# Weights prepared one stage earlier, and a new order of VectorE's products, in a graph, mixer and expert layer

### What is the reference?

```python
x = x + gnn(xn, edge_attr_8, edge_attr_4, ...) + mix(xn)   # xn = layernorm(x); x is 6250 x 256, 206250 edges
x = x + ffn(layernorm(x))
# gnn, the part that matters here: y = projected rows (es, ev are the rows of y at dst), w = mlp(edge_attr)
m0a = wA * es * sh0
m0b = wD * einsum('eud,ed->eu', ev, sh1) * INV_SQRT3
m1a = wB[:, :, None] * es[:, :, None] * sh1[:, None, :]
m1b = wC[:, :, None] * ev * sh0[:, :, None]
ns, nv = segment_sum(concat(m0a, m0b), src), segment_sum(concat(m1a, m1b), src)
dn = rsqrt(max(deg, 1)); out = (ns, nv) * dn @ (w2_s, w2_v) / sqrt(128) + self-connection, then RMS norm by g_s, g_v
# mix: its output is rescaled row by row: expmap0 and projection, after + b_res
# ffn: one pair of experts of eight, routed by the mean row: gelu(x @ W1 + b1) @ W2 + b2, weighted, + x, layer norm
```

### Which lines change?

Five things are done. The gathering stage's SyncE waits for the offsets table alone ahead of its first loads. `w_node2` is loaded, rearranged and scaled in the gathering stage, and the root and reciprocal of the degree are taken there. The tail's SyncE then loads the router's weights under another semaphore. The two experts' weights are loaded at the end of the tail, as soon as the picks are written, and the layer norm's rows ahead of them. In the gathering loop, `top` moves one step later, between the one-hot matrices, and `raised` and `vectors` change places; GpSimd's wait for its buffer counts six products instead of five.

```diff
@@ phase_gather
+    w2 = e.w2 = ar.take(4, P)
+    offs_ld, w2_ld = S("offsets_ld"), e.part_ld[0]
-    mix_t, x_t, bres = ar.take(D), ar.take(D), ar.take(D)
-    junk = ar.take(D // 2).bitcast(BF16)
+    mix_t, x_t, bres = ar.take(D), big.take(D), ar.take(D)
+    junk = lane.bitcast(BF16)
 # SyncE
-            for n, table in enumerate((offs, here, ahead, behind, to)):
-                sp.dma_start(table[0:1], e.plan_d[n:n + 1]).then_inc(pl_ld, 16)
+            sp.dma_start(offs[0:1], e.plan_d[0:1]).then_inc(offs_ld, 16)
+            for n, table in enumerate((here, ahead, behind, to)):
+                sp.dma_start(table[0:1], e.plan_d[n + 1:n + 2]).then_inc(pl_ld, 16)
...
-            sp.wait_ge(pl_ld, PLAN * 16 + 16)
+            sp.wait_ge(offs_ld, 16)
...
+                if g == 0 and isinstance(u, int) and u == 0:          # finish
+                    sp.dma_start(w2, io["w_node2"]).then_inc(w2_ld, 16)
...
+                if g == 0:                                            # middle
+                    sp.wait_ge(w2_ld, 16 + 16)
+                    sp.dma_start(w2[64:128, 0, 64:128], io["w_node2"][64:128, 2, 64:128]).then_inc(w2_ld, 16)
+                    sp.dma_start(w2[0:64, 3, 64:128], io["w_node2"][0:64, 1, 0:64]).then_inc(w2_ld, 16)
+                    sp.dma_start(w2[:, 1], io["w_node2"][:, 2]).then_inc(w2_ld, 16)
+                    sp.dma_start(w2[:, 2], io["w_node2"][:, 1]).then_inc(w2_ld, 16)
 # GpSimd
-                free(pool, prod, 6 * (s + 1 - TP) - 1)
+                free(pool, prod, 6 * (s + 1 - TP))
 # VectorE (its wait, ScalarE's and TensorE's for pl_ld: PLAN * 16 + 16 becomes PLAN * 16)
+                    link(dve.reciprocal(dn, dn))                      # middle
...
+                    dve.wait_ge(w2_ld, 16 + 16 * 5)                   # join, u == 0
+                    dve.tensor_scalar(w2, w2, float(128 ** -0.5 / 8), None, ALU.mult).then_inc(w2_rdy, 1)
...
+                    dve.tensor_scalar(w2[64:128, 3], w2[64:128, 3], INV_SQRT3, None, ALU.mult).then_inc(w2_rdy, 1)
...
-            ring_steps(dve, finish, middle, join, (dot1, 1), (sources(0), 0), (dot2, 1), (sources(1), 0), (dot3, 1), (factor, 0), (vectors(0), 0),
-                       (raised(0), 0), (top, 0), (vectors(1), 0), (raised(1), 0))
+            ring_steps(dve, finish, middle, join, (dot1, 1), (sources(0), 0), (top, 1), (dot2, 1), (sources(1), 0),
+                       (dot3, 1), (factor, 0), (raised(0), 0), (vectors(0), 0), (raised(1), 0), (vectors(1), 0))
 # ScalarE
+                    act.activation(dn, e.deg[:], ACT.Sqrt).then_inc(gam_a, 1)   # middle
@@ phase_tail
+def expert_weights(ar):
+    return ar.take(2, 2, FF), ar.take(2, 4, D), ar.take(2, 4), ar.take(2, D), ar.take(D), ar.take(D)
...
-    w2 = ar.take(4, P)
+    f1, f2, fb1, fb2, lng, lnb = expert_weights(ar)
+    w2, dn = e.w2, e.dn
...
-            sp.dma_start(w2, io["w_node2"]).then_inc(w_ld, 16)        # and its four parts, after a wait
...
+            sp.dma_start(lng, io["ln_g"].broadcast_to([P, D])).then_inc(f_ld, 16)     # after the last row loads
+            sp.dma_start(lnb, io["ln_b"].broadcast_to([P, D])).then_inc(f_ld, 16)
+            sp.wait_ge(v, B0 + 34)
+            chosen = [sp.value_load(e.pick[0:1, n:n + 1], min_val=0, max_val=NE - 1) for n in range(2)]
+            for n, ex in enumerate(chosen):
+                sp.dma_start(f1[:, n], io["ffn1"][bass.ds(ex, 1)].rearrange("o (k p) f -> p (o k) f", p=P)
+                             ).then_inc(f1_ld, 16)
...
-            dve.wait_ge(a, 1)
-            link(dve.reciprocal(dn, dn))
-            dve.wait_ge(w_ld, 16 + 16 * 5)
-            scale = float(128 ** -0.5 / 8)
-            dve.tensor_scalar(w2, w2, scale, None, ALU.mult).then_inc(w_rdy, 1)
-            dve.wait_ge(w_rdy, 1)
-            dve.tensor_scalar(w2[64:128, 3], w2[64:128, 3], INV_SQRT3, None, ALU.mult).then_inc(w_rdy, 1)
...
-            act.activation(dn, e.deg[:], ACT.Sqrt, bias=0.0).then_inc(a, 1)
@@ phase_experts
-            chosen = [sp.value_load(...) for n in range(2)]           # and the loads that follow it
```

More of the change, by code:

```diff
@@ L172, in setup @@
     e.C = e.sb("region_c", [P, 2 * NP])
-    e.arena = Arena(e.sb("scratch", [P, 14300]), 14300)
+    e.arena = Arena(e.sb("scratch", [P, 14304]), 14304)
     e.ident = e.sb("ident", [P, P])
@@ L1199, in phase_gather @@
     y = [big.take(TP, D) for _ in range(TP)]
+    w2 = e.w2 = ar.take(4, P)
     ident = e.ident
     S = e.sem
+    offs_ld, w2_ld = S("offsets_ld"), e.part_ld[0]
+    w2_rdy = e.w2_rdy = S("w2_ready")
     pl_ld, ln_i, consts = S("plan_ld"), S("lane_iota"), S("zeros_and_lane")
@@ L1209, in phase_gather @@
     io = e.io
-    mix_t, x_t, bres = ar.take(D), ar.take(D), ar.take(D)
-    junk = ar.take(D // 2).bitcast(BF16)
-    nf2, o2, gam, dl, th = (e.stat[:, k] for k in (3, 9, 10, 6, 7))
+    mix_t, x_t, bres = ar.take(D), big.take(D), ar.take(D)
+    junk = lane.bitcast(BF16)
+    nf2, o2, gam, dl, th, dn = (e.stat[:, k] for k in (3, 9, 10, 6, 7, 0))
+    e.dn = dn
     ft_ld, ft, ft_sq, ft_st, gam_v, gam_a = (S(n) for n in (
@@ L1285, in _ @@
             dve.wait_ge(consts, 2)
-            dve.wait_ge(pl_ld, PLAN * 16 + 16)
+            dve.wait_ge(pl_ld, PLAN * 16)
             def sources(h):
@@ L1367, in middle @@
                 if g == 1:
-                    dve.wait_ge(gam_a, 2)
+                    dve.wait_ge(gam_a, 3)
                     link(dve.tensor_scalar(nf2, nf2, MIN_NORM, None, ALU.max))
                     link(dve.reciprocal(dl, nf2))
+                    link(dve.reciprocal(dn, dn))
                 if g == 3:
-                    dve.wait_ge(gam_a, 3)
+                    dve.wait_ge(gam_a, 4)
                     link(dve.tensor_scalar(th, th, MAXN, None, ALU.min))
@@ L1376, in join @@
             def join(u, g):
+                if g == 0 and isinstance(u, int) and u == 0:
+                    dve.wait_ge(w2_ld, 16 + 16 * 5)
+                    dve.tensor_scalar(w2, w2, float(128 ** -0.5 / 8), None, ALU.mult).then_inc(w2_rdy, 1)
+                if g == 1 and isinstance(u, int) and u == 0:
+                    dve.wait_ge(w2_rdy, 1)
+                    dve.tensor_scalar(w2[64:128, 3], w2[64:128, 3], INV_SQRT3, None, ALU.mult).then_inc(w2_rdy, 1)
                 if g == 2:
-                    dve.wait_ge(gam_v, 7)
+                    dve.wait_ge(gam_v, 8)
                     dve.wait_ge(ft_ld, 32 * u + (16 * NT + 32))
@@ L1387, in _ @@
             link(dve.tensor_scalar(gam, gam, ATANH_MAXN, 1.0, ALU.mult, ALU.min))
-            ring_steps(dve, finish, middle, join, (dot1, 1), (sources(0), 0), (dot2, 1), (sources(1), 0), (dot3, 1), (factor, 0), (vectors(0), 0),
-                       (raised(0), 0), (top, 0), (vectors(1), 0), (raised(1), 0))
+            ring_steps(dve, finish, middle, join, (dot1, 1), (sources(0), 0), (top, 1), (dot2, 1), (sources(1), 0),
+                       (dot3, 1), (factor, 0), (raised(0), 0), (vectors(0), 0), (raised(1), 0), (vectors(1), 0))
         @block.scalar
         def _(act):
-            act.wait_ge(pl_ld, PLAN * 16 + 16)
+            act.wait_ge(pl_ld, PLAN * 16)
             def dot(it, k):
@@ L1450, in _ @@
                 clear(e.banks[k]).then_inc(cleared, 1)
-            pe.wait_ge(pl_ld, PLAN * 16 + 16)
+            pe.wait_ge(pl_ld, PLAN * 16)
             def window(it, k):
@@ L1478, in phase_tail @@
     ar.reset()
-    w2 = ar.take(4, P)
+    f1, f2, fb1, fb2, lng, lnb = expert_weights(ar)
+    w2, dn = e.w2, e.dn
     own = ar.take(G7, D)
     aggT = ar.take(2, 512)
-    dn = ar.take(NT)
     junk = ar.take(D).bitcast(BF16).rearrange("p (k d) -> p k d", k=2)
@@ L1499, in phase_tail @@
     xc = e.C[:, :].rearrange("p (c n) -> p c n", c=2)
-    w_rdy, v, a, p, c_rdy = (S(n) for n in ("w2_ready", "route_vec", "route_act", "route_pe", "route_const"))
+    w_rdy = e.w2_rdy
+    f_ld, f1_ld = e.part_ld[2:4]
+    v, a, p, c_rdy = (S(n) for n in ("route_vec", "route_act", "route_pe", "route_const"))
     own_ld, OWN0 = e.stored, 32 * (NT // G7)
     x_ld, X0, NX = e.conv_st, 16 * (N // 512 + 1), NCH
-    w_ld, r_ld = e.part_ld[0:2]
+    br_ld, r_ld = e.part_ld[0:2]
     t_done, aT, prod, g_rdy, sq, roots, norms = (S(n) for n in (
@@ L1509, in phase_tail @@
     b_t, b_r, b_x, b_sum = (e.banks[n:n + 2] for n in (0, 2, 4, 6))
-    B0 = 1
+    B0 = 0
     with nc.Block() as block:
@@ L1526, in _ @@
                 load_own(i)
[L1527 to L1533, removed]
+            sp.dma_start(wr, io["wr"].rearrange("(k p) n -> p k n", p=P)).then_inc(br_ld, 16)
+            sp.dma_start(br[0:1], io["br"]).then_inc(br_ld, 16)
             for i in range(NT):
@@ L1539, in _ @@
                     load_own(i + G7)
+            sp.dma_start(lng, io["ln_g"].broadcast_to([P, D])).then_inc(f_ld, 16)
[5 more added lines that the diff above has]
+                             ).then_inc(f1_ld, 16)
+            for n, ex in enumerate(chosen):
```

(20 more changed lines are left out.)

### What does the profiler show before the change?

How to read it: one execution, slowest core, us unless ns; L and a number is a source line. 1 busy time by engine, 2 the same in 40 slices (tenths; PEclk the granted TensorE clock), 3 DMA queues, 4 the chain that set the end, 5 groups by cost and what they waited for, 6 DMA issues and landing times. The chain is left out here.

```text
span 4841.4 us, 107094 instructions
## 1 busy us (share of the span) xinstructions
PE 4165.7 (86%) x16332; PEld 2294.3 (47%) x16333; DVE 3775.9 (78%) x9505; ACT 3255.1 (67%) x10357; POOL 3329.7 (69%) x3494
## 2 busy tenths in 40 slices
PE   4888989878888888858888888888888888888998
PEld 3676555566666666623333332233323233336566
DVE  8766666688888888858888888888888888878123
ACT  5455333368888888637887877777777777768222
POOL 4777777777777777767777777777777777752500
PEclk9999999999999999979999999999999999999999
DMA  4444444444444444347777777777777777753000
GB/s 135 134 156 157 151 149 149 148 139 138 137 136 135 137 138 137 127 139 218 221 222 218 223 220 219 220 220 228 227 226 226 225 224 224 223 168 99 31 17 27
DMA packets 525166, 807.21 MB, mean 167 GB/s; under 512 B 168839, under 2 KB 297991, under 8 KB 525068
## 3 DMA queue, kind: packets, MB, share of 16 engines
q0 software_dynamic: 159744, 441.38, 28.9%
q1 hardware_dynamic: 365324, 364.73, 25.7%
HBM read 530.89 MB, written 274.87 MB: 166 GB/s over the span
## 5 line engine op out<-in xcount | busy, mean ns | idle before, releaser
L1275 POOL DMA_INDIRECT region_c<-y_d,scratch x1712 | 1665.7, 973 | 541.2 <-issue 407.8
L536 POOL DMA_INDIRECT sorted_d<-scratch x1616 | 1562.3, 967 | 550.6 <-issue 496.2
L1465 PE MATMUL ring<-region_c,scratch 128*128 128x512 f32 x3424 | 1707.3, 621 | 269.3 <-DVE region_c L1357 267.3
L1042 PE MATMUL ring<-scratch 128*128 128x256 f32 x3232 | 884.1, 400 | 184.8 <-DVE scratch L627 100.2
L1465 PEld LDWEIGHTS ring<-region_c,scratch 128*128 128x128 f32 x3424 | 584.1, 190 | 901.4 <-issue 901.4
L1402 ACT ACTIVATE bank<-region_c,scratch 128x64 f32<-128x64 f32 x3424 | 958.8, 303 | 26.6 <-DMA region_c<-y_d,scratch 25.1
L1411 ACT ACTIVATE acc<-ring x857 | 508.3, 593 | 455.7 <-ACT acc L1411 219.1
L1042 PEld LDWEIGHTS ring<-scratch 128*128 128x128 f32 x3232 | 580.1, 193 | 438.0 <-DVE scratch L627 151.8
L1402 ACT ACTIVATE scratch<-region_c,scratch 128x64 f32<-128x64 f32 x1712 | 574.1, 335 | 0.0
L1320 DVE TENSOR_TENSOR region_c<-region_c,scratch 128x384 f32<-128x384 f32 x856 | 471.8, 551 | 0.0
L1334 DVE TENSOR_TENSOR region_c<-bank,scratch 128x384 f32<-128x384 f32 x856 | 470.5, 550 | 0.0
(11 more groups left out here) (307 smaller groups left out, 6362.9 us busy)
## 6 DMA issues: line engine op xcount, KB each, us to landing
scratch<-sorted_d SPq DMA_DIRECT2D x856, 262.0 KB
region_c<-y_d,scratch POOLq DMA_INDIRECT x1712
sorted_d<-scratch POOLq DMA_INDIRECT x1616
region_c<-conv_d SPq DMA_DIRECT2D x49, 384.0 KB
conv_d<-acc SPq DMA_DIRECT2D x72, 256.0 KB
scratch<-mix_d SPq DMA_DIRECT2D x98, 128.0 KB
mix_d<-scratch SPq DMA_DIRECT2D x98, 128.0 KB
scratch<-in_a_dram SPq DMA_DIRECT2D x101, 64.0 KB
```

Of the source, the lines that this page charges most:

```text
L536: pool.indirect_dma_start(e.sorted_d, bass.IndirectOffsetOnAxis(ap=idx[:, slot:slot + 1], axis=0), rows[:, slot], None).then_inc(put[slot] ...
L1042: mm = pe.matmul(bank_w[s][:, k * D:(k + 1) * D], h2T[h][:, q * P:(q + 1) * P], w3z[:, k], start=True, stop=True)
L1275: pool.indirect_dma_start(y[k][:, t], None, e.y_d, bass.IndirectOffsetOnAxis(ap=pay[k][:, t, DST:DST + 1].bitcast(U32), axis=0)).then_inc( ...
L1465: mm = pe.matmul(e.ring[:, bass.ds(now, 512)], hot[k][:, t], msg[k][:, t], start=False, stop=(t % 2 == 1), skip_group_check=True)
```

### How long did it take before?

| what | value |
|---|---|
| time, median of three (lowest to highest) | 4848.25 us (4845.57 to 4848.5) |
| the profiled execution: its time, its span | 4843.25 us, 4841.4 us |
| PE, DVE, ACT, POOL busy | 86%, 78%, 67%, 69% |
| granted TensorE clock | 0.979 of full speed |
| first and last row gather | 2135.0 and 4328.7 us |
| first instructions of the tail | 4341.1 us |
| gathers, L1275 POOL | 1665.7 us busy in 1712 |
| window matmuls, L1465 PE | 1707.3 us busy in 3424 |
| first expert product to end of span | 4486.2 to 4841.4 us |

### Did it help?

Slower: a run takes 0.52% more time than it did.

The changed kernel takes 4873.51 us (4865.94 to 4876.16, five runs), against 4847.49 us of the kernel before beside it: a ratio of 1.0052, with a 95% interval of 1.004 to 1.0064. The forecast was 4829 us.

What follows compares the result with a forecast made beforehand. The prediction took GpSimd's row gathers to bound the gathering loop. Gains of 3 us from spreading and 3.5, 9 and 3.5 us at three boundaries sum to 19 us, from 4848.25 to 4829 us, range 4802 to 4842 us.

Steps and rivals of the forecast that it cites:

- GpSimd's gathers bound the loop: Gathering loop, 2300 to 3900 us: gathers busy 1215.2 us and idle 385.9 us fill the window; only a different gather time counts.
- The short wait between `factor` and `raised`: VectorE in the gathering loop: the new order may uncover this wait, which 0.62 us a step of waiting for rows absorbs.
- the three boundaries: Where every engine stands still: gathering start 3.5 us, tail start 9 us, experts' first product 3.5 us, all gained by earlier loads.
- I credit the spreading with 3 us: Gathering loop: of about 70 us in which VectorE's accesses may have a part, the new order of products gains 3 us.
- The new order lies off the path: Gathering loop: VectorE waits 194.0 us for gathered rows, so reordering its products, with its work unchanged, does not set the time.
- The way to the other side: Gathering loop: gathers get longer under the new order, 0.02 us on each of 1712, 34 us, giving 4866 us.
- The chance of 0.04: Whole kernel: the chance given to the change making it slower by over 0.2%.

### Why was the prediction wrong?

**The main cause.** The kernel got 25 us slower because the new order of VectorE's products makes GpSimd's gathers longer. A gather that starts while VectorE runs an instruction with both tensor inputs in SBUF ends only 0.82 us after that instruction. In each step these are `factor`, `top` and two called `vectors`, and in some steps an update of the mixer's rows; the two called `raised` have one input in PSUM and hold nothing up. The old order let this happen 215 times in the profiled execution and the new one 431 times; the sum of the gathers' time above 0.945 us rose from 48.8 to 91.4 us, and the stretch from first to last gather from 2193.7 to 2236.6 us. With nothing but the new order the kernel took 1.0081 of the time before. When `vectors` took one of its inputs from PSUM, in the new order and with other values for it, that sum fell to 31.2 us and the kernel to 0.9948 of the time before.

**Right: GpSimd's gathers bound the loop.** The prediction read from their busy and idle time, which fill the window, that only a change of the gathers' time would count. Every run bears this out: the time from first to last gather follows the sum of their time above 0.945 us (18.9 us with 2166.2 us, 44.6 with 2189.7, 91.4 with 2236.6). The short wait between `factor` and `raised` that it allowed for came, 14.8 us on VectorE in all steps together, and VectorE still waited 264.1 us for gathered rows.

**Right: the three boundaries.** It took 16 us for loads started earlier: 3.5, 9 and 3.5 us. The two traces have 3.7, 8.4 and 3.1 us, 15.2 us in all. With the old order put back, and all else of the change kept, the kernel took 0.9972 of the time before, 13.5 us less (8 to 19 us by the interval). In the tail the first projection came 1.5 us after the first instruction, where it had come 12.1 us after it before the change. Of these 10.6 us the tail kept 8.4, as new waits came up behind it, such as that of VectorE for the side input, 4.08 us:

```profile
4383.31 0.82 SPq L1545 DMA_DIRECT2D scratch<-sc_d  x2
...
4384.82 1.13 PE L1745 MATMUL ring<-scratch 128*128 128x128 f32 x8 [0.40 <-ACT scratch L1695]
...
4391.88 0.48 DVE L1597 SCALAR_TENSOR_TENSOR acc<-ring,stat,scratch 128x256 f32<-128x256 f32 x1 [4.08 <-DMA scratch<-sc_d]
```

**The failed step: "I credit the spreading with 3 us".** The prediction noted that the gathers' mean start-to-start time, 1.282 us, was 0.04 us above the shortest, about 70 us in all, "in which VectorE's accesses may have a part", and then gave the new order a small gain out of it. The part was real, 48.8 us in the trace before, and the sign was wrong: with nothing but the new order the kernel lost 39 us (31 to 47 us by the interval). "The new order lies off the path" is where it slipped: VectorE's own time was off the path, but which of its instructions runs when a gather starts was on it. The line's minimum, median and maximum of 940, 946 and 1677 ns already said that a few gathers wait for something, and the timeline beside them would have said for what.

**What spreading did.** The old order had its products in two pairs, 1.27 us apart, which is one gather pitch (1.25 us). A gather held by the first `vectors` was pushed so far that the next one missed the second, or met its last 0.15 us and lost 0.02 us: 1 of 215 lengthened gathers was held by the second `vectors` and none by `top`. The new order sets the two `vectors` 0.94 us apart and `top` 3.07 us behind `factor`, and the second `vectors` held 135. The total length of such instructions did not change, only how they fall against the gathers. Exchanging `vectors` and `raised` alone gave 1.0008 and 266 lengthened gathers; moving `top` alone gave 1.0016 and 332. In the first the two `vectors` are 1.27 us apart again, and the second held none. In the second they are 0.94 us apart and the second held 62, fewer than the 130 that were expected from the new order. So the distance explains which products are hit; how often each is hit in all is not explained by it alone, and that stays open.

**The way to the other side** was named, but not why it should come: gathers 0.02 us longer each, 34 us, 4866 us. They came out 0.025 us longer each, 42.9 us, and the kernel at 4873.51 us, outside the range of 4802 to 4842 us. The chance of 0.04 was too small for a term of which the rows showed 70 us and no cause.

### What carries over to other kernels?

Where GpSimd's indirect DMAs set the pace, look at the spread of their durations, and lay VectorE's instructions beside the long ones: here those with both tensor inputs in SBUF held up a gather that started under them, and those with an input in PSUM did not. Taking one input of the two `vectors` from PSUM took 23 us off in the old order and about 50 us in the new one, without a removed instruction. Those two kernels took a factor that happened to lie in PSUM, with other values than the layer's. What it costs to bring the right factor there is not shown. Spacing such products apart is no gain in itself: of the four orders measured, the one with both pairs one pitch of the gathers apart lost least, and another order has to be tried on the chip.

### What did the runs show of the hardware?

A "product" is here a VectorE instruction with both tensor inputs in SBUF. A gather that starts within 0.05 us after a product has begun may still go first: of 77 gathers of the changed kernel that started so, 53 took their usual 0.95 us and 24 were held. Under the row updates, which are scalar_tensor_tensor and not tensor_tensor, six gathers in two other runs went first though they started 0.05 to 0.09 us after the beginning. All 408 that started later under a product, at least 0.15 us ahead of its end, ended 0.81 to 0.83 us after it. That is 0.13 us less than the usual 0.947 us of a gather, so that a product which ends less than 0.13 us after the gather's start costs nothing: 42 such gathers before the change took 0.949 us at most. Two products back to back can hold one gather through both, to 1.68 us.

The other way round nothing is held: 551 `vectors` of the changed kernel started while a gather was running and took 0.548 us on average, the 303 others 0.550 us, and they followed the instruction before them as closely. The mean of all `vectors` was 549 ns after and 551 ns before.
